# Rotary matmuls two steps behind their projection, with a ring of four product buffers

## The chip, the cores and the metric

The kernel runs on all 8 cores of one Trainium2 chip. Each core works on its own two sequences; nothing is exchanged. The metric is the device time in microseconds of the slowest core.

## The reference

A transformer layer in which attention and a gated feed-forward part stand side by side on one normalised input: 16 sequences of 2048 tokens, 1024 channels, 16 heads of 64.

```python
xn = layernorm(x)
K, Q, V = split(xn @ W_kqv.T);  Q = rope(Q);  K = rope(K)
attn = softmax(causal(Q @ K.T / 8)) @ V @ W_o.T
xr = mu_r*xn + (1-mu_r)*shift(xn);  xk = mu_k*xn + (1-mu_k)*shift(xn)
ffn = sigmoid(xr @ W_r.T) * (relu(xk @ W_k.T)**2 @ W_v.T)
y = x + attn + ffn
```

`rope` turns each pair of channels by an angle that depends on the position: r1 = x1 cos - x2 sin, r2 = x1 sin + x2 cos.

## The kernel before

A core's two sequences are cut into eight blocks of 512 tokens. Block b has J = b mod 4, and its queries look at J + 1 chunks of 512 keys. The program runs over steps; a block has 64 of them (step g belongs to block g // 64). Every engine's program is written by a loop over the steps, so the order on each engine is fixed by hand, and the engines meet at semaphores.

In each step TensorE computes one unit of scores (128 queries of one head against all keys so far), a part of the product of probabilities and V ("PV", `pv`, L643, for a set of units that is some steps old), and one "filler". A filler is one 128x512 result of a projection: K, Q or V, output O, the feed-forward's r, k and v, or the sums s and q for the norm. `fillers` (L132) lays down a table FILL with a step for each; AT tells which filler a step has. Fillers of K 4 to 7 stand at steps 0 to 3 of a block, Q 4 to 7 at steps 14 to 18, K 0 to 3 and Q 0 to 3 of the next block at steps 40 to 43 and 53 to 56.

PSUM has eight banks. In blocks with J of 0 or 1 the scores use banks 0 to 3, PV bank 6, and the fillers go round banks 4, 5 and 7. In blocks with J of 2 or 3 the scores need banks 0 to 5, and all fillers have bank 7 alone (`fill_banks`, L182).

A K or Q projection needs the rotary step. It goes through four members:

1. the filler itself on TensorE (L595, eight matmuls),
2. two products on VectorE with the maps of sine and cosine into a pair of buffers in the tile `rt` (`take`, L748 and L749 for K, L752 and L753 for Q),
3. two matmuls on TensorE, with the identity and with a swap matrix, that add the two products (`rope`, L605 and L606), into the bank in which the projection stood,
4. a copy by ScalarE into `ktil` or `q` (`rope_out`, L915).

`rope(i)` stands one step behind the filler, behind the scores and PV of that step and ahead of its filler. The ring of product buffers has two places. `wait_bank` (L537) lets a filler start only when the last user of its bank is out: for K and Q that is the copy (semaphore a_rope), for others VectorE's or ScalarE's evacuation. With J of 3 a unit's scores come in two pairs of chunks: the first at the head of the step, the second between the two halves of the filler (L691 to L693).

On VectorE a step has the row maximum of its unit (L797; with J of 3 L802 and L807), the normalised PV result (L834), then `take` of the step's filler, and small work. On ScalarE it has the exponentials of its unit (L877; with J of 3 L881 and L883), then `rope_out` of the step's own filler, then the evacuation of the next step's filler if it is V, r or k. The exponentials release the score banks. SyncE's queue holds the transposes of the probabilities (L407), weight reloads (L382) and weight stores (L386); GpSimd's queue holds the first loads of the weights with a cast (L444), the load of x (L451), the residual and the store of y.

Of the kernel before, what the change touches and what calls it, by code (L numbers as in the profile page):

```python
# [226 lines left out]
def last_on_bank(bank, i):  # L227

    for k in range(i - 1, -1, -1):
        if BANK[k] == bank:  # L230
            return k
    return -1
# [14 lines left out]
def build_program():  # L247
# [68 lines left out]
    by_sin = [rt[:][:, 1024 * i:1024 * i + 512] for i in range(2)]  # L316
    by_cos = [rt[:][:, 1024 * i + 512:1024 * i + 1024] for i in range(2)]
# [218 lines left out]
    def tensor(e):  # L536
        def wait_bank(i):  # L537

            k = last_on_bank(BANK[i], i)
            if k >= 0 and FILL[k][1] in "KQ":  # L540
                e.wait_ge(a_rope, rope_count(k))
            elif k >= 0:
                e.wait_ge(a_fl if by_act(FILL[k][1]) else v_fl, evac_count(k))
# [56 lines left out]
        def rope(i):  # L600
            R = rope_count(i)
            e.wait_ge(v_fl, evac_count(i))
            if R == 1:
                e.wait_ge(g_init, 9)
            e.matmul(bank(BANK[i]), ident[:], by_cos[R % 2], start=True, stop=False)  # L605
            e.matmul(bank(BANK[i]), swap[:], by_sin[R % 2], start=False, stop=True).then_inc(p_rope, 1)  # L606

# [17 lines left out]
        def score_wait(b, u, part):  # L625
# [6 lines left out]
            elif b:  # L632
                early = (1, 1, 0, 0)[k] if J == 0 else (2, 0)[k] if J == 1 else 0 if J == 2 else (1, 0, 0)[k]
                e.wait_ge(a_exp, pb - early)
                if J == 2 and k == 1:
                    end = max(i for i, f in enumerate(FILL) if f[0] < 64 * b)
                    for bk in (4, 5):
                        i = last_on_bank(bk, end + 1)
                        if FILL[i][1] in "KQ":
                            e.wait_ge(a_rope, rope_count(i))  # L640
                        e.wait_ge(a_fl if by_act(FILL[i][1]) else v_fl, evac_count(i))
# [26 lines left out]
        for g in range(FIRST, LAST):  # L668
# [3 lines left out]
            if live:  # L672
# [9 lines left out]
                else:  # L682
                    scores(b, u, (0, 1), 2 * (2 * u % 3))
            for S in range(len(SETS)):
                if PVS[S] <= g < PVS[S] + DUR[SETS[S][0] % NJ]:
                    pv(S, g - PVS[S])
            if g - 1 in AT and FILL[AT[g - 1]][1] in "KQ":
                rope(AT[g - 1])
            if g in AT:
                filler(AT[g], 0)  # L690
            if live and J == 3:  # L691
                score_wait(b, u, 1)
                scores(b, u, (2, 3), 2 * ((2 * u + 1) % 3))  # L693
            if g in AT:
# [3 lines left out]
    def vector(e):  # L698
# [25 lines left out]
        def take(i):  # L724
# [5 lines left out]
            if kind in "KQ":  # L730
                if n % 4 == 0:
                    e.wait_ge(d_map, 16 * (b + 1))
                if rope_count(i) > 2:
                    e.wait_ge(p_rope, rope_count(i) - 2)
# [11 lines left out]
            elif kind == "K":  # L746
                R = rope_count(i) % 2
                e.tensor_tensor(out=by_sin[R], in0=src, in1=smap, op=OP.mult)  # L748
                e.tensor_tensor(out=by_cos[R], in0=src, in1=cmap, op=OP.mult).then_inc(v_fl, 1)  # L749
            elif kind == "Q":  # L750
                R = rope_count(i) % 2
# [258 lines left out]
```

## Time and profile before

| | us |
|---|---|
| median of 3 runs | 2107.33 |
| lowest and highest run | 2064.03, 2130.61 |
| profiled execution | 2046.41 |
| its span, on the slowest core | 2044.8 |
| spans of the eight cores | 1996.7 to 2044.8 |
| TensorE busy | 1581.3 (77%) |
| VectorE busy | 1208.2 (59%) |
| ScalarE busy | 865.6 (42%) |
| GpSimd busy | 291.4 (14%) |

PE is TensorE, DVE VectorE, ACT ScalarE, POOL GpSimd and SP SyncE. The span runs from a core's first to its last instruction. In the trace the blocks begin at 77.2, 255.0, 473.4, 729.0, 1063.1, 1238.9, 1457.1 and 1713.5 us, each with the first score matmul of its first unit. PEclk is the share of full speed that was granted to TensorE; DMA share is the mean busy share of the core's 16 DMA engines and can pass 1 where packets of several queues overlap.

### The profile page before, as it was taken

The numbers are of one execution on the slowest core, as the hardware profiler recorded it, in microseconds if no ns is written. First come the engines' busy times: TensorE is split into PE (matmuls) and PEld (weight loads), VectorE is DVE, ScalarE is ACT, GpSimd is POOL, SyncE is SP. The second block draws the span as 40 slices with busy tenths as digits, with TensorE's granted clock in tenths as the row PEclk, the third lists the DMA queues.
The fourth block names the chain that finished last, engine by engine and source line by source line (L and its number), as shares of the span: only waits on it lengthen the run. The fifth ranks groups of instructions, "written<-read, shape, count | busy, mean of one in ns | idle before, by whom it ended". The sixth has DMA issues, their size and how long they took to land.

```text
span 2044.8 us, 31967 instructions; the slowest of 8 cores (1996.7 to 2044.8 us)
## 1 busy us (share of the span) xinstructions
PE 1581.3 (77%) x8832; PEld 683.1 (33%) x8832; DVE 1208.2 (59%) x1746; ACT 865.6 (42%) x1632; POOL 291.4 (14%) x362
## 2 busy tenths in 40 slices
PE   3667877886888868787768987888788887877784
PEld 1323432342333423232324333334243342323332
DVE  3436565656566667476565646565664766765662
ACT  0233343443445436354433433444343543545651
POOL 3115011400031000030000400040001300001100
PEclk8998999897899979888879998999798997988877
DMA  8799899866898878876784747897779886778885
GB/s 142 114 158 189 170 149 209 173 151 119 165 224 159 155 133 173 188 155 139 149 149 114 202 123 111 156 213 155 135 154 217 169 156 135 155 162 178 156 149 113
DMA packets 684810, 323.02 MB, mean 158 GB/s; under 512 B 613968, under 2 KB 650848, under 8 KB 683616
## 3 DMA queue, kind: packets, MB, share of 16 engines
q1 hardware_dynamic: 643712, 272.72, 65.9%
q0 software_dynamic: 40928, 48.25, 15.3%
q8 instruction: 80, 1.31, 0.3%
q14 instruction: 90, 0.74, 0.1%
HBM read 169.88 MB, written 31.46 MB: 98 GB/s over the span
## 4 chain that ended last, share of the span: by engine, by line
PE 49%; DVE 12%; DMA 11%; issue 11%; SPq 8%; ACT 6%; POOL 2%; DVEq 0%; ACTq 0%; POOLq 0%
PE ps L595 26%; PE ps L616 7%; DMA pt<-pbuf 7%; SPq L407 6%; PE ps L583 6%; PE ps L662 4%; PE ps L605 2%; DMA xn<-x 2%; DVE nm L797 2%; DVE rt L749 1%; DVE rt L753 1%; POOL f L458 1%; DVE xn L717 1%; PE ps L606 1%; ACT pbuf L883 1%
## 5 line engine op out<-in xcount | busy, mean ns | idle before, releaser
L877 ACT ACTIVATE pbuf<-ps,nm 128x128 bf16<-128x128 f32 (+11 forms) x384 | 365.2, 952 | 327.6 <-DVE nm L797 252.5
L797 DVE TENSOR_REDUCE nm<-ps 128x1 f32<-128x128 f32 (+11 forms) x384 | 388.4, 1016 | 170.4 <-PE ps L621 168.3
L616 PE MATMUL ps<-ktil,q 64*128 64x512 bf16 (+3 forms) x1280 | 367.5, 374 | 106.9 <-ACT pbuf L877 64.2
L595 PE MATMUL ps<-f,wbuf 128*128 128x512 bf16 x1536 | 396.1, 398 | 26.4 <-ACT tmp L902 9.4
L595 PE MATMUL ps<-xn,wbuf 128*128 128x512 bf16 x1024 | 303.4, 443 | 72.8 <-ACT ktil L915 33.2
L807 DVE TENSOR_SCALAR_CACHE_REDUCE ps<-ps,nm 128x640 f32<-128x640 f32 (+3 forms) x128 | 139.8, 1093 | 180.7 <-PE ps L621 177.3
L467 POOL CAST rb<-rec 128x256 bf16<-128x256 f32 (+1 forms) x96 | 49.4, 514 | 1316.4 <-DVE rec L823 1316.4
L881 ACT ACTIVATE pbuf<-ps,nm 128x1024 bf16<-128x1024 f32 x128 | 142.5, 1113 | 220.8 <-DVE ps L807 207.1
L662 PE MATMUL ps<-pt,vtok 128*64 128x256 bf16 (+2 forms) x2048 | 180.3, 309 | 70.1 <-DMA pt<-pbuf 60.8
L616 PEld LDWEIGHTS ps<-ktil,q 64*128 64x128 bf16 x1280 | 83.0, 96 | 390.9 <-issue 377.1
L595 PEld LDWEIGHTS ps<-f,wbuf 128*128 128x128 bf16 x1536 | 135.5, 100 | 211.6 <-issue 81.5
L595 PEld LDWEIGHTS ps<-xn,wbuf 128*128 128x128 bf16 x1024 | 102.4, 108 | 236.7 <-issue 163.0
L802 DVE TENSOR_REDUCE nm<-ps 128x1 f32<-128x1024 f32 x128 | 156.0, 1219 | 10.5 <-PE ps L616 10.2
L662 PEld LDWEIGHTS ps<-pt,vtok 128*64 128x64 bf16 x2048 | 106.8, 119 | 119.9 <-issue 105.7
L595 PE MATMUL ps<-attn,wbuf 128*128 128x512 bf16 x512 | 127.1, 389 | 21.5 <-DVE f L758 11.5
L605 PE MATMUL ps<-rt,ident 128*128 128x512 bf16 x128 | 51.2, 400 | 112.1 <-DVE rt L749 57.7
L583 PE MATMUL ps<-wbuf,xn 128*128 128x256 bf16 x1024 | 125.4, 274 | 7.6 <-ACT ktil L915 4.4
L883 ACT ACTIVATE pbuf<-ps,nm 128x640 bf16<-128x640 f32 (+3 forms) x128 | 121.3, 947 | 0.0
L620 PE MATMUL ps<-mtile,sel 64*128 64x128 bf16 x512 | 114.4, 225 | 0.0
L748 DVE TENSOR_TENSOR rt<-ps,mapblk 128x512 bf16<-128x512 f32 x64 | 44.2, 691 | 115.6 <-PE ps L595 115.6
L915 ACT ACTIVATE ktil<-ps 128x512 bf16<-128x512 f32 x64 | 38.1, 596 | 162.8 <-PE ps L606 162.8
L583 PEld LDWEIGHTS ps<-wbuf,xn 128*128 128x128 bf16 x1024 | 95.0, 98 | 31.6 <-issue 17.4
(69 smaller groups left out, 1493.9 us busy)
## 6 DMA issues: line engine op xcount, KB each, us to landing
wbuf<-wtmp SPq DMA_DIRECT2D x196, 512.0 KB, 4.2
y<-f POOLq DMA_DIRECT2D x8, 2048.0 KB, 10.2
wtmp<-wbuf SPq DMA_DIRECT2D x28, 512.0 KB, 6.4
xn<-x POOLq DMA_DIRECT2D x8, 1024.0 KB, 12.2
pt<-pbuf SPq DMA_TRANSPOSE x512, 4.1
f<-x POOLq DMA_DIRECT2D x16, 512.0 KB, 11.9
wbuf<-wkqvt POOLq DMA_DIRECT2D x12, 512.0 KB, 10.2
mapblk<-ropemaps SPq DMA_DIRECT2D x8, 512.0 KB, 7.7
```

Of the source, the lines that this page charges most:

```text
L407: e.dma_start_transpose(out=pt_set(b, s)[:, j, 0:kext // 128, 128 * tl:128 * tl + 128], in_=p_slot(b, u)[:, 0:kext]).then_inc(d_p[U % 6], 16)
L583: mm = e.matmul(out[:, 256 * half:256 * half + 256], xn3[:, ci, 1 + 128 * tt:129 + 128 * tt], wb[:, ci, :], start=(ci == 0), stop=(ci == C ...
L595: mm = e.matmul(out, wb[:, ci, 128 * fc2:128 * fc2 + 128], rhs, start=(ci == 0), stop=(ci == CH - 1))
L616: mm = e.matmul(ps[:, co:co + N], qs, kt3[r:r + 64, h // 2, 512 * chn:512 * chn + N], start=True, stop=not D)
L620: e.matmul(ps[:, c:c + 128], sel[r:r + 64, 64:192], mtile[r:r + 64, 64:192], start=False, stop=False)
L662: mm = e.matmul(ps[64 * j:64 * j + 64, 512 * 6 + qs:512 * 6 + qh], vt3[:, kti, 64 * (h0 + j):64 * (h0 + j) + 64], pt_set(b, s)[:, j, kti, ...
L797: e.tensor_reduce(out=nm[:, u:u + 1], in_=ps[:, co:co + kext], axis=AX.X, op=OP.max, negate=True).then_inc(v_max, 1)
L802: e.tensor_reduce(out=nm0[:, u:u + 1], in_=ps[:, c0:c0 + 1024], axis=AX.X, op=OP.max, negate=True).then_inc(v_max, 1)
L807: e.tensor_scalar(out=ps[:, c1:c1 + k1], in0=ps[:, c1:c1 + k1], scalar1=-1.0, scalar2=nm0[:, u:u + 1], op0=OP.mult, op1=OP.min, accum_out= ...
L877: e.activation(P[:, 0:kext], ps[:, co:co + kext], AF.Exp, bias=nm[:, u:u + 1], scale=1.0, accum_out=l0[:, u:u + 1]).then_inc(a_exp, 1)
L881: e.activation(P[:, 0:1024], ps[:, c0:c0 + 1024], AF.Exp, bias=nm[:, u:u + 1], scale=1.0, accum_out=l0[:, u:u + 1]).then_inc(a_exp, 1)
L883: e.activation(P[:, 1024:kext], ps[:, c1:c1 + k1], AF.Exp, bias=nm[:, u:u + 1], scale=-1.0, accum_out=l1[:, u:u + 1]).then_inc(a_exp, 1)
```

## The change

The rotary pair of filler i moves from one step behind the filler to two (`rope_step`), and inside the step from behind PV to the place right behind the scores. The copy on ScalarE moves one step with it. The product ring has four places instead of two, cut from the same tile. The wait for a bank is now found from a list of all uses, fillers and rotary results: where a filler has used the bank since, the rotary pair waits for its evacuation too (`wait_use`), as an older result shares the bank with it. In steps of J = 3 with a rotary pair the filler's first half moves behind the second pair of score chunks, so that the filler stands in one piece.

```diff
+def rope_step(i):
+    return FILL[i][0] + 2
+ROPE_AT = {rope_step(i): i for i in ROPES}
+USES = sorted([(FILL[i][0], 1, i) for i in range(len(FILL))] + [(rope_step(i), 0, i) for i in ROPES])
+def use_before(bank, g, is_filler):
+    for st, what, i in reversed(USES):
+        if (st, what) < (g, is_filler) and BANK[i] == bank:
+            return what, i
+    return None
...
+        def wait_use(bk, g, is_filler):
+            use = use_before(bk, g, is_filler)
...
+            what, k = use
+            if what == 0:
+                e.wait_ge(a_rope, rope_count(k))
+            else:
+                e.wait_ge(a_fl if by_act(FILL[k][1]) else v_fl, evac_count(k))
         def wait_bank(i):
-            k = last_on_bank(BANK[i], i)
-            if k >= 0 and FILL[k][1] in "KQ":
-                e.wait_ge(a_rope, rope_count(k))
-            elif k >= 0:
-                e.wait_ge(a_fl if by_act(FILL[k][1]) else v_fl, evac_count(k))
+            wait_use(BANK[i], FILL[i][0], 1)
...
         def rope(i):
             R = rope_count(i)
             e.wait_ge(v_fl, evac_count(i))
+            wait_use(BANK[i], rope_step(i), 0)
...
-            e.matmul(bank(BANK[i]), ident[:], by_cos[R % 2], start=True, stop=False)
-            e.matmul(bank(BANK[i]), swap[:], by_sin[R % 2], start=False, stop=True).then_inc(p_rope, 1)
+            e.matmul(bank(BANK[i]), ident[:], by_cos[R % 4], start=True, stop=False)
+            e.matmul(bank(BANK[i]), swap[:], by_sin[R % 4], start=False, stop=True).then_inc(p_rope, 1)
...
                     scores(b, u, (0, 1), 2 * (2 * u % 3))
+            if g in ROPE_AT:
+                rope(ROPE_AT[g])
             for S in range(len(SETS)):
                 if PVS[S] <= g < PVS[S] + DUR[SETS[S][0] % NJ]:
                     pv(S, g - PVS[S])
-            if g - 1 in AT and FILL[AT[g - 1]][1] in "KQ":
-                rope(AT[g - 1])
-            if g in AT:
+            late = g in ROPE_AT and live and J == 3
+            if g in AT and not late:
                 filler(AT[g], 0)
             if live and J == 3:
                 score_wait(b, u, 1)
                 scores(b, u, (2, 3), 2 * ((2 * u + 1) % 3))
+            if g in AT and late:
+                filler(AT[g], 0)
...
-                if rope_count(i) > 2:
-                    e.wait_ge(p_rope, rope_count(i) - 2)
+                if rope_count(i) > 4:
+                    e.wait_ge(p_rope, rope_count(i) - 4)
...
-            if g in AT and FILL[AT[g]][1] in "KQ":
-                rope_out(AT[g])
+            if g + 1 in ROPE_AT:
+                rope_out(ROPE_AT[g + 1])
```

In the rows below L605 and L606 (L620 and L621 in the changed kernel) are the rotary pair, L616 (L631) a chunk of scores and the two rows behind some of them its causal mask, L662 (L673) is PV, and L595 (L609) the matmuls of a filler. The semaphore v_fl tells of VectorE's product or evacuation, a_rope of ScalarE's copy, a_exp of the exponentials.

TensorE in block 0 (one chunk), steps 53 to 55, where the first Q projections of block 1 stand, before:

```order
L595 MATMUL ps<-xn,wbuf 128x512 [waits a_fl,v_ln,d_w1]
L595 MATMUL ps<-xn,wbuf 128x512 x7
L616 MATMUL ps<-ktil,q 128x512 [waits a_exp]
L620 MATMUL ps<-mtile,sel 128x128
L621 MATMUL ps<-mtile,sel 128x64
L605 MATMUL ps<-rt,ident 128x512 [waits v_fl]
L606 MATMUL ps<-rt,swap 128x512
L595 MATMUL ps<-xn,wbuf 128x512 [waits v_fl,v_ln]
```

The same place now:

```order
L609 MATMUL ps<-xn,wbuf 128x512 [waits a_fl,v_ln,d_w1]
L609 MATMUL ps<-xn,wbuf 128x512 x7
L631 MATMUL ps<-ktil,q 128x512 [waits a_exp]
L635 MATMUL ps<-mtile,sel 128x128
L636 MATMUL ps<-mtile,sel 128x64
L609 MATMUL ps<-xn,wbuf 128x512 [waits v_fl,v_ln]
L609 MATMUL ps<-xn,wbuf 128x512 x7
L631 MATMUL ps<-ktil,q 128x512 [waits a_exp]
L635 MATMUL ps<-mtile,sel 128x128
L636 MATMUL ps<-mtile,sel 128x64
L620 MATMUL ps<-rt,ident 128x512 [waits v_fl]
L621 MATMUL ps<-rt,swap 128x512
```

The second projection now stands between the first one and its rotary pair.

TensorE in block 3 (four chunks), step 55, in the run of Q projections of block 4, before:

```order
L616 MATMUL ps<-ktil,q 128x512 [waits a_exp]
L616 MATMUL ps<-ktil,q 128x512
L662 MATMUL ps<-pt,vtok 64x256 x12
L662 MATMUL ps<-pt,vtok 64x128 x2
L605 MATMUL ps<-rt,ident 128x512 [waits v_fl]
L606 MATMUL ps<-rt,swap 128x512
L595 MATMUL ps<-xn,wbuf 128x512 [waits a_rope,v_ln,d_w1]
L595 MATMUL ps<-xn,wbuf 128x512 x3
L616 MATMUL ps<-ktil,q 128x512 [waits a_exp]
L616 MATMUL ps<-ktil,q 128x512
L620 MATMUL ps<-mtile,sel 128x128
L621 MATMUL ps<-mtile,sel 128x64
```

The same step now:

```order
L631 MATMUL ps<-ktil,q 128x512 [waits a_exp]
L631 MATMUL ps<-ktil,q 128x512
L620 MATMUL ps<-rt,ident 128x512 [waits v_fl]
L621 MATMUL ps<-rt,swap 128x512
L673 MATMUL ps<-pt,vtok 64x256 x12
L673 MATMUL ps<-pt,vtok 64x128 x2
L631 MATMUL ps<-ktil,q 128x512 [waits a_exp]
L631 MATMUL ps<-ktil,q 128x512
L635 MATMUL ps<-mtile,sel 128x128
L636 MATMUL ps<-mtile,sel 128x64
L609 MATMUL ps<-xn,wbuf 128x512 [waits a_rope,v_ln,d_w1]
L609 MATMUL ps<-xn,wbuf 128x512 x7
```

The rotary pair is ahead of PV, and PV and the second pair of score chunks stand between it and the filler that waits for its copy. The wait of L620 on v_fl here is for the product of step 54's filler, the newer one.

## Rows read from the trace of the kernel before

**Rows 1.** Spans and mean granted TensorE clock: the slowest and the shortest core.
```profile
core 0: 2044.8 us, clock 0.892
...
core 6: 1996.7 us, clock 0.904
```

**Rows 2.** The page's groups: busy us, mean ns, idle us before, what ended it.
```profile
L595 PE MATMUL ps<-xn,wbuf 128*128 128x512 bf16 x1024 | 303.4, 443 | 72.8 <-ACT ktil L915 33.2
...
L605 PE MATMUL ps<-rt,ident 128*128 128x512 bf16 x128 | 51.2, 400 | 112.1 <-DVE rt L749 57.7
```

**Rows 3.** Windows of blocks 0, 1, 4 and 5: us, busy by engine, PEclk, DMA share, GB/s.
```profile
77.20:255.00 177.80, 130.65 (x737) 59.06 (x737) 94.11 (x166) 61.03 (x169) 42.24 (x47) 0.91 0.97 162
255.00:473.40 218.40, 171.12 (x945) 74.74 (x945) 134.79 (x181) 91.63 (x176) 36.36 (x41) 0.94 0.93 167
...
1063.10:1238.90 175.80, 149.85 (x833) 67.18 (x834) 91.14 (x167) 61.16 (x170) 32.47 (x36) 0.93 0.59 146
1238.90:1457.10 218.20, 175.45 (x944) 75.20 (x945) 134.10 (x181) 91.74 (x176) 33.20 (x37) 0.91 0.85 160
```

**Rows 4.** Timeline of block 4, step 55: start, us, instruction, idle before it.
```profile
1216.00 1.91 PE L595 MATMUL ps<-xn,wbuf 128*128 128x512 bf16 x8
...
1218.01 0.69 DVE L752 SCALAR_TENSOR_TENSOR rt<-ps,mapblk 128x512 bf16<-128x512 f32 x1 [1.99 <-PE ps L595]
...
1218.62 0.68 DVE L753 SCALAR_TENSOR_TENSOR rt<-ps,mapblk 128x512 bf16<-128x512 f32 x1
...
1219.45 0.38 PE L605 MATMUL ps<-rt,ident 128*128 128x512 bf16 x1 [1.14 <-DVE rt L753]
...
1219.93 1.91 PE L595 MATMUL ps<-xn,wbuf 128*128 128x512 bf16 x8
```

**Rows 5.** Timeline of block 6, steps 42 and 43 (three chunks).
```profile
1631.01 3.49 PE L595 MATMUL ps<-xn,wbuf 128*128 128x512 bf16 x8 [1.08 <-ACT ktil L915]
...
1634.60 0.69 DVE L748 TENSOR_TENSOR rt<-ps,mapblk 128x512 bf16<-128x512 f32 x1 [3.96 <-PE ps L595]
...
1635.19 0.84 PE L662 MATMUL ps<-pt,vtok 128*64 128x256 bf16 x12
...
1636.04 0.38 PE L605 MATMUL ps<-rt,ident 128*128 128x512 bf16 x1
...
1636.73 0.60 ACT L915 ACTIVATE ktil<-ps 128x512 bf16<-128x512 f32 x1 [4.57 <-PE ps L606]
...
1637.74 1.91 PE L595 MATMUL ps<-xn,wbuf 128*128 128x512 bf16 x8 [1.11 <-ACT ktil L915]
```

**Rows 6.** Timeline of block 7, steps 3 and 4 (four chunks).
```profile
1740.60 1.03 PE L595 MATMUL ps<-xn,wbuf 128*128 128x512 bf16 x4 [0.94 <-ACT ktil L915]
...
1741.57 0.49 PE L616 MATMUL ps<-ktil,q 64*128 64x512 bf16 x2
...
1742.08 1.04 PE L595 MATMUL ps<-xn,wbuf 128*128 128x512 bf16 x4
...
1743.59 0.79 PE L662 MATMUL ps<-pt,vtok 128*64 128x256 bf16 x12
...
1746.46 1.03 PE L583 MATMUL ps<-wbuf,xn 128*128 128x256 bf16 x8 [1.15 <-ACT ktil L915]
```

**Rows 7.** TensorE's waits in blocks 4 and 5: us in total, times, longest.
```profile
PE ps L605 <- DVE rt L749: 17.0, 14, 5.2
PE ps L605 <- DVE rt L753: 15.8, 16, 1.2
```

**Rows 8.** The same from the start to 140.9 us (block 0, step 26).
```profile
PE ps L605 <- DVE rt L749: 14.4, 8, 4.5
...
PE ps L605 <- DVE rt L753: 10.8, 8, 1.5
```

**Rows 9.** The same from 140.9 us to the end of block 1.
```profile
PE ps L572 <- DMA xn<-x: 17.4, 1, 17.4
PE ps L662 <- DMA pt<-pbuf: 13.4, 1, 13.4
PE ps L605 <- DVE rt L753: 11.5, 12, 1.4
PE ps L605 <- DVE rt L749: 11.1, 11, 1.4
```

**Rows 10.** Timeline of block 2's first steps: ScalarE's exponentials and the second filler.
```profile
482.68 1.22 ACT L877 ACTIVATE pbuf<-ps,nm 128x1152 bf16<-128x1152 f32 x1 [9.42 <-DMA pt<-pbuf]
...
484.73 3.32 PE L595 MATMUL ps<-xn,wbuf 128*128 128x512 bf16 x8 [4.71 <-ACT ktil L915]
```

More of the change, by code:

```diff
@@ L224, in rope_count @@
     return ROPES.index(i) + 1
[L227 to L232, printed above, removed]
+def rope_step(i):
[7 more added lines that the diff above has]
+    return None
 def sq_step(b, c):
@@ L315, in build_program @@
     f33 = f3[:].rearrange("p (c t) -> p c t", c=CH)
-    by_sin = [rt[:][:, 1024 * i:1024 * i + 512] for i in range(2)]
-    by_cos = [rt[:][:, 1024 * i + 512:1024 * i + 1024] for i in range(2)]
+    by_sin = [rt[:][:, 1024 * i:1024 * i + 512] for i in range(4)]
+    by_cos = [rt[:][:, 1024 * i + 512:1024 * i + 1024] for i in range(4)]
     rtw = rt[:].bitcast(F32)
@@ L536, in tensor @@
     def tensor(e):
-        def wait_bank(i):
-            k = last_on_bank(BANK[i], i)
-            if k >= 0 and FILL[k][1] in "KQ":
-                e.wait_ge(a_rope, rope_count(k))
-            elif k >= 0:
-                e.wait_ge(a_fl if by_act(FILL[k][1]) else v_fl, evac_count(k))
+        def wait_use(bk, g, is_filler):
+            use = use_before(bk, g, is_filler)
+            if use is None:
+                return
+            what, k = use
[3 more added lines that the diff above has]
+                e.wait_ge(a_fl if by_act(FILL[k][1]) else v_fl, evac_count(k))
+        def wait_bank(i):
+            wait_use(BANK[i], FILL[i][0], 1)
             if BANK[i] < 6 and FILL[i][0] >= 64 * NBLK:
@@ L635, in score_wait @@
                 if J == 2 and k == 1:
-                    end = max(i for i, f in enumerate(FILL) if f[0] < 64 * b)
                     for bk in (4, 5):
[L638 to L641, printed above, removed]
+                        wait_use(bk, 64 * b, 0)
         def pv(S, part):
@@ L746, in take @@
             elif kind == "K":
-                R = rope_count(i) % 2
+                R = rope_count(i) % 4
                 e.tensor_tensor(out=by_sin[R], in0=src, in1=smap, op=OP.mult)
@@ L750, in take @@
             elif kind == "Q":
-                R = rope_count(i) % 2
+                R = rope_count(i) % 4
                 e.scalar_tensor_tensor(out=by_sin[R], in0=src, scalar=0.125, in1=smap, op0=OP.mult, op1=OP.mult)
```

## The prediction

> **What bounds the kernel now.** I read the spans of the cores first, then the page's groups of instructions, then TensorE's waits stretch by stretch, and last the timeline of three single steps. The profiled execution took 2046.41 us, 1.6 us more than its span of 2044.8 us [rows 1]. The eight cores lie within 2.5%, so one core can be read for all.
>
> The groups [rows 2] show the wait that the change is about. TensorE sat idle for 112.1 us before its 128 rotary pairs, always for VectorE's products. It sat idle for another 72.8 us before the matmuls that follow on xn, mostly for ScalarE's copy of the rotary result. Together that is 185 us in a span that TensorE sets nearly everywhere else.
>
> The windows by block [rows 3] tell where DMA is near its limit. DMA share is 0.97 in block 0 and 0.93 in block 1, against 0.59 in block 4 and 0.85 in block 5. A microsecond won on TensorE in blocks 0 and 1 can therefore be given back to a transfer.
>
> The timelines show two different cases. In the blocks with one or two chunks of keys, fillers rotate over banks 4, 5 and 7. There [rows 4] VectorE starts its first product at the filler's end, finishes the second 1.3 us later, and TensorE stands 1.14 us before the rotary matmul. The next filler starts right behind the rotary pair, so the product is the only wait: a step takes 3.9 us (1216.00 to 1219.93), and without the wait 2.8.
>
> In the blocks with three or four chunks every filler and every rotary result uses bank 7. There [rows 5, 6] a closed loop runs: filler, product, rotary pair, ScalarE's copy, next filler. In the three-chunk step [rows 5] the product begins at 1634.60, the rotary matmul at 1636.04, the copy at 1636.73 and the next filler at 1637.74, that is 3.14 us from product to filler. The PV matmuls of that step (0.84 us) lie inside this and cost nothing.
>
> **The change part by part.**
>
> *Nothing is added in work.* The 128 rotary pairs, products and copies stay; their order and the waits change. The product ring grows from two to four within a tile that is already there. No DMA is added. What is queued behind each is the same engine's next step.
>
> *One and two chunks, and the lead-in.* The rotary pair now stands one filler later. A filler of 1.91 us [rows 4] covers the 1.3 us product and its signal, and its bank comes round only three fillers later, so the copy is covered too. The whole wait before the rotary matmul can go. Late next is VectorE: in these blocks it works 52% to 62% of the time [rows 3], but at each block's start it is behind with mixes, which is why the longest rotary wait is 5.2 us [rows 7].
>
> - Blocks 4 and 5 together wait 17.0 + 15.8 = 32.8 us [rows 7]. Of this I leave 5.8 at the block starts, where VectorE is the bound: 27 us won. Bounds 15 and 33.
> - Lead-in and the first half of block 0: 14.4 + 10.8 = 25.2 us of waits [rows 8]. Two or three of the sixteen stay, 4 us. But at the end of this stretch TensorE stands 17.4 us for the load of the next x [rows 9], behind GpSimd's queue of weight loads and stores at a DMA share of 0.97. That wait ends when the transfer ends, so most of an early arrival is only waited longer. I take 7 us of 21. Bounds 0 and 21.
> - The rest of block 0 and block 1: 11.5 + 11.1 = 22.6 us [rows 9]. There is one more DMA wait in block 1, of 13.4 us on the transposes [rows 9], with the share at 0.93. I take 15. Bounds 5 and 23.
>
> *Three chunks.* The new order is scores, rotary pair of the filler before last, PV, filler. The rotary pair now also waits for the filler just before it to leave bank 7, which is that filler's product. So the loop reads: filler, its product, the older rotary pair, its copy, next filler. It has the same four members and the same 3.14 us [rows 5]. PV moves from before the rotary pair to behind it and is hidden in either place. A run of four projections gains at its first pair (the second filler waits for a product of 1.4 us and no copy) and loses the same at its end, where the first two fillers behind the run now each meet the shared bank. I put these steps at nothing, bounds -10 and +15.
>
> One case is better. At the start of block 2 ScalarE stands 9.42 us for a transpose, with the rotary copy queued behind it, and the second filler waits 4.71 us [rows 10]. Blocks 3, 6 and 7 have the same order, and I treat them alike. That filler no longer needs the copy; only the third does. I take 1.5 us of each such wait, and 6 us for the four. Bounds 0 and 12.
>
> *Four chunks.* Here the late pair of score chunks stood in the middle of the filler. It now stands ahead of it in steps with a rotary pair, between the pair and the filler that waits for the copy. In [rows 6] the loop from one filler's first half (1740.60) to the next (1746.46) is 5.86 us. Of this the late chunks take 0.5 us (1741.57 to 1742.08), and PV 0.8 us hides part of the product. Now the late chunks run inside the wait for the copy (1.15 us). That is worth 0.5 us at each of 24 projections, so 12 us, less 4 us because the products no longer overlap PV. With 1 us at each of the six run starts on top, 14 us. Bounds -10 and +30.
>
> The sum is 27 + 7 + 15 + 0 + 6 + 14 = 69 us off 2046.4, so a profiled execution of 1977 us.
>
> The median of the runs shown, 2107.33 us, lies 61 us above the profiled execution, their lowest, 2064.03 us, 18 us above. I add 21 us, what the fast end of the runs lies above the profiled one, and name 1998 us as the time.
>
> *The clock.* The granted clock over the span is 0.892 [rows 1]. That is 2 x 0.108 x 2044.8 = 442 us at 1.2 GHz and the rest at 2.4 GHz. Eight filler matmuls last 3.49 us at the lower level and 1.91 us at the upper [rows 5]. I count nothing for it in the sum, because the loop of the three-chunk steps, where the low stretches are, keeps its idle time. The Trainium skill ("TensorE: Matmul & The Clock Gate", section "What's actually happening") says that the throttled state is the default and that activity releases it. By that rule the denser one- and two-chunk steps would also gain at the lower level. The trace shows these steps mostly at the upper level already [rows 3], 0.91 to 0.94, so by the trace the rule has little to work on there.
>
> **The rivals.**
>
> *DMA takes the gain back.* For it: shares near 1 in blocks 0 and 1, waits of 17.4 and 13.4 us on transfers [rows 9]. Against: block 4 at 0.59 has room. Then the first two blocks give nothing, block 5 half of its 11 us, and the four-chunk blocks nothing: 16 + 6 + 6 = 28 us won, 2018 us profiled, 2039 us timed.
>
> *The clock rises with the density.* If the four-chunk steps lose their waits and twelve fillers more run at the upper level, 12 x 1.6 = 19 us come on top: 1958 us profiled, 1979 us timed. The rule of the skill named above would be behind it. Against: the loop in three-chunk blocks is as long as before.
>
> *Slower: the older result blocks the shared bank.* The place is bank 7 in blocks 2, 3, 6 and 7, 56 rotary pairs. The rotary pair now heads the step and waits for the newest product before PV may start, while before 0.8 us of PV lay in front of it. If ScalarE's copy then comes behind a whole softmax unit (1.3 us or more) and does not hide PV, each of the 56 costs 0.8 + 1.0 us more, 101 us. Against 49 us won in the other blocks that is 2098 us profiled, 2119 us timed. It decides from 49 / 56 = 0.9 us per pair on. Against it: the copy already waits for TensorE and not for ScalarE's own work in [rows 5, 6].
>
> *The change does not do what it says.* If VectorE and not the place of the rotary pair set the one-chunk step, the wait would only move to the scores. VectorE's idle time of 1.99 us before the product [rows 4] speaks against it.
>
> **How the numbers follow.** The forecast of 1998 us gets 0.60, DMA taking it back 0.18, the clock rising 0.12, slower 0.10. The range goes from 1948 to 2068 us: the lower end is the clock rival with the upper bounds of half the terms, the upper end passes DMA's rival. A measurement of this kernel can tell about 2%, 41 us. The forecast wins 69, and 0.04 of its 0.60 falls short of 41; DMA's rival is within 2%, and so is 0.04 of the slower one's 0.10. Faster by over 2% gets 0.56 + 0.12 = 0.68, within 2% gets 0.04 + 0.18 + 0.04 = 0.26, slower 0.06.
>
> **What would show it.** TensorE's idle time before the rotary matmul should fall from 112.1 us to some 60. In blocks 2, 3, 6 and 7, where it is 112.1 - 32.8 - 25.2 - 22.6 = 31.5 us now, it should grow, since PV no longer covers the product there; elsewhere some 10 should be left. Blocks 4 and 5 should be some 16 and 11 us shorter, and the waits on ScalarE's copy in blocks 2 and 6 about as long as before. A step with a rotary pair in block 4 should take 2.6 to 2.8 us. The forecast is wrong if the waits for x in block 0 or for transposes in block 1 grow by what the rotary waits lose, or if three-chunk steps become longer than 5.1 us at the upper clock.

## The result, and the profile after

| | us |
|---|---|
| before, median of 5 runs (lowest, highest) | 2064.03 (2056.41, 2130.61) |
| changed, median of 5 runs (lowest, highest) | 1952.51 (1944.60, 1976.94) |
| ratio, undisturbed runs | 0.9476, 95% interval 0.9433 to 0.9520 |
| profiled execution, before and changed | 2046.41, 1944.60 |

The medians take in every execution; the ratio here, and those of the experiments, leave out executions in which the cores of a die ran at a lower granted clock than the others.

The changed kernel is 5.2% faster, by 0.0524 x 2064 = 108 us. The forecast of 1998 us had 69 us. It had the direction and the main mechanism; its size was a third too small.

I read core 1 of the changed kernel here. Its span is close to the slowest and its matmul records are complete. The spans:

```profile
core 1: 1939.4 us, clock 0.902
...
core 6: 1943.1 us, clock 0.896
```

The groups of core 1 that answer to [rows 2]; L620 is the rotary matmul and L609 the filler now:

```profile
L609 PE MATMUL ps<-xn,wbuf 128*128 128x512 bf16 x1024 | 282.6, 422 | 52.8 <-DVE xn L734 11.5 <-DVE rt L763 9.4 <-ACT q L929 9.1
L620 PE MATMUL ps<-rt,ident 128*128 128x512 bf16 x128 | 50.7, 396 | 43.2 <-DVE rt L763 21.2 <-DVE rt L767 18.6 <-DVE f L770 1.6
```

The idle time before the rotary pair fell from 112.1 to 43.2 us, that before the projections from 72.8 to 52.8. Together they lost 89 us against core 0 of [rows 2]; against core 1 of the kernel before, which had 106.6 and 82.0 us, they lost 93. The windows of blocks 0, 1, 4 and 5, against [rows 3]:

```profile
63.90:225.80 161.90, 134.25 (x737) 59.97 (x736) 95.04 (x165) 61.56 (x169) 41.22 (x47) 0.91 1.07 179
225.80:442.10 216.30, 173.87 (x944) 75.08 (x944) 134.19 (x181) 92.97 (x176) 35.88 (x41) 0.91 1.01 173
...
1007.40:1164.80 157.40, 147.57 (x832) 66.91 (x833) 90.77 (x167) 62.18 (x170) 32.91 (x36) 0.95 0.69 163
1164.80:1360.60 195.80, 170.77 (x944) 74.30 (x945) 134.33 (x181) 92.97 (x176) 33.16 (x37) 0.95 0.88 178
```

In block 4 TensorE is busy 147.6 of 157.4 us, where it was 149.9 of 175.8. Block 1 hardly moved on this core, at a DMA share of 1.01.

Two windows over the whole span of core 1, before and changed, show that TensorE's busy time (the first number behind the length) fell too, for the same 8832 matmuls:

```profile
0.00:2034.90 2034.90, 1578.33 (x8832) 684.07 (x8832) 1209.53 (x1746) 865.94 (x1632) 288.30 (x362) 0.90 0.83 159
```

```profile
0.00:1939.40 1939.40, 1559.12 (x8832) 684.24 (x8832) 1210.15 (x1746) 870.45 (x1632) 289.32 (x362) 0.90 0.86 167
```

The section on the prediction comes back to this.

One step is too little to judge a block by, and cores differ by some us. The table below takes the start of each block at its first row maximum on VectorE and gives the mean over the eight cores, from the profiled execution of each kernel. The last column is the mean span.

```
                 lead   b0     b1     b2     b3     b4     b5     b6     b7     span
before           82.4   173.7  213.2  253.9  331.5  182.3  210.1  255.5  330.9  2033.5
changed          69.2   159.2  206.8  251.0  315.3  163.6  193.7  250.6  325.6  1934.9
changed again    69.0   159.9  203.0  251.3  314.5  162.6  193.0  250.0  322.8  1926.1
1 far, wide      69.6   158.3  202.3  256.9  327.0  165.2  194.6  252.7  331.5  1958.2
2 far, narrow    82.1   173.7  216.4  252.3  315.3  182.7  209.4  250.7  325.7  2008.4
3 far at start   69.1   168.9  216.8  255.9  329.2  182.7  207.7  251.2  331.9  2013.4
4 ring of two    69.4   157.6  202.7  250.3  316.8  165.5  192.9  249.7  323.0  1928.0
5 halves         69.9   158.7  205.4  248.8  327.4  165.0  193.0  250.8  334.2  1953.4
6 behind PV      70.4   160.6  204.9  252.5  312.5  162.6  193.0  250.8  326.2  1933.5
7 near, piece    69.6   159.5  203.5  257.7  311.0  164.6  195.6  257.2  324.9  1943.4
8 short, narrow  69.4   158.8  205.9  241.0  304.5  165.1  192.9  238.5  323.0  1899.0
9 short, wide    69.0   155.9  204.1  254.5  315.0  163.6  193.3  249.3  325.6  1930.4
10 all in piece  69.2   158.7  203.4  252.1  313.6  164.7  193.0  249.5  334.2  1938.4
11 near, all     69.5   159.5  201.5  252.3  319.7  163.2  192.4  250.4  336.6  1945.1
```

"Wide" means the lead-in and blocks 0, 1, 4 and 5, where fillers have three banks; "narrow" means blocks 2, 3, 6 and 7, where bank 7 is shared. "Far" is two steps behind, "near" one. Kernels that treat a block alike agree on it within some 6 us, which is the noise of a row.

In the changed kernel the wide stretches lost 13.2 + 14.5 + 6.4 + 18.7 + 16.4 = 69 us and the narrow blocks 2.9 + 16.2 + 4.9 + 5.3 = 29 us. Read down a column, the kernels with one order agree better than one row can tell: block 1 takes 213.2 to 216.8 us with the near pair and 201.5 to 206.8 with the far one.

The step of block 4 that answers to [rows 4], from the timeline of core 1:

```profile
1144.46 1.92 PE L609 MATMUL ps<-xn,wbuf 128*128 128x512 bf16 x8
1144.84 0.68 DVE L767 SCALAR_TENSOR_TENSOR rt<-ps,mapblk 128x512 bf16<-128x512 f32 x1
...
1146.31 0.39 PE L631 MATMUL ps<-ktil,q 64*128 64x512 bf16 x1
1146.48 0.69 DVE L766 SCALAR_TENSOR_TENSOR rt<-ps,mapblk 128x512 bf16<-128x512 f32 x1 [0.37 <-PE ps L609]
...
1146.71 0.39 PE L620 MATMUL ps<-rt,ident 128*128 128x512 bf16 x1
...
1147.16 1.91 PE L609 MATMUL ps<-xn,wbuf 128*128 128x512 bf16 x8
```

The rotary matmul has no idle time in brackets: its product ended at 1145.52, 1.2 us before it, while the next filler ran. The newer projection's product begins at 1146.48 beside it. From filler to filler it is 2.70 us, where it was 3.93. That is the whole 1.14 us wait of [rows 4] and a little more. In blocks 4 and 5 the rotary waits of [rows 7], 32.8 us on core 0, are 3.6 us on core 1 (means over the cores: 32.2 and 4.2):

```profile
PE ps L620 <- DVE rt L763: 2.1, 1, 2.1
...
PE ps L620 <- DVE rt L767: 1.5, 2, 1.2
```

The three-chunk step with PV in block 6, against [rows 5]:

```profile
1528.89 0.69 DVE L762 TENSOR_TENSOR rt<-ps,mapblk 128x512 bf16<-128x512 f32 x1 [2.51 <-PE ps L609]
...
1530.33 0.38 PE L620 MATMUL ps<-rt,ident 128*128 128x512 bf16 x1 [0.81 <-DVE rt L763]
...
1530.98 0.85 PE L673 MATMUL ps<-pt,vtok 128*64 128x256 bf16 x12
1531.02 0.60 ACT L929 ACTIVATE ktil<-ps 128x512 bf16<-128x512 f32 x1 [3.12 <-PE ps L621]
...
1531.87 1.91 PE L609 MATMUL ps<-xn,wbuf 128*128 128x512 bf16 x8
```

From product to next filler it is 2.98 us against 3.14. TensorE's wait moved from ahead of the filler to ahead of the rotary pair, and PV from one side of the pair to the other; the loop is nearly as long.

The four-chunk step of block 3, against [rows 6]:

```profile
967.41 1.92 PE L609 MATMUL ps<-xn,wbuf 128*128 128x512 bf16 x8
967.67 1.29 DVE L821 TENSOR_SCALAR_CACHE_REDUCE ps<-ps,nm 128x1024 f32<-128x1024 f32 x1 [1.25 <-PE ps L636]
969.44 0.69 DVE L766 SCALAR_TENSOR_TENSOR rt<-ps,mapblk 128x512 bf16<-128x512 f32 x1 [0.41 <-PE ps L609]
...
970.87 0.38 PE L620 MATMUL ps<-rt,ident 128*128 128x512 bf16 x1 [1.01 <-DVE rt L767]
...
971.39 0.44 PE L631 MATMUL ps<-ktil,q 64*128 64x512 bf16 x2
971.56 0.60 ACT L929 ACTIVATE q<-ps 128x512 bf16<-128x512 f32 x1
...
972.41 1.91 PE L609 MATMUL ps<-xn,wbuf 128*128 128x512 bf16 x8 [0.48 <-ACT q L929]
```

The filler stands in one piece. The second row maximum (L821) runs beside it, and the next score pair runs inside the wait for the copy, of which 0.48 us is left. From filler to filler it is 5.00 us, where [rows 6] had 5.86 in another block and with PV in the step; experiments 5 and 7 compare the orders in block 3 itself.

### The profile page after: what moved, and what is told of

It reads as the page before. It is cut to its first block, busy times and chain, and to the rows that moved or that the text cites. A ratio compares the mean times of both kernels' runs of the same rounds, so it can differ in the third digit from the quotient of the medians.

```text
span 1943.1 us, 31951 instructions; the slowest of 8 cores (1921.5 to 1943.1 us)
## 1 busy us (share of the span) xinstructions
PE 1543.3 (79%) x8690; PEld 685.4 (35%) x8832; DVE 1211.0 (62%) x1746; ACT 870.8 (45%) x1632; POOL 292.0 (15%) x362
## 4 chain that ended last, share of the span: by engine, by line
PE 49%; DMA 12%; issue 12%; DVE 11%; SPq 8%; ACT 6%; POOL 2%; DVEq 0%; another core or an unknown queue 0%; ACTq 0%; POOLq 0%
PE ps L609 25%; PE ps L631 8%; DMA pt<-pbuf 6%; PE ps L597 6%; SPq L415 6%; PE ps L673 5%; DVE nm L811 2%; DMA xn<-x 2%; DMA wtmp<-wbuf 2%; POOL f L466 2%; PE ps L620 2%; ACT pbuf L891 2%; DVE ps L821 1%; ACT pbuf L895 1%; DVE xn L731 1%
## 5 line engine op out<-in xcount | busy, mean ns | idle before, releaser
L631 PE MATMUL ps<-ktil,q 64*128 64x512 bf16 (+3 forms) x1280 | 367.0, 374 | 130.6 <-ACT pbuf L891 81.2
L609 PE MATMUL ps<-f,wbuf 128*128 128x512 bf16 x1469 | 386.1, 401 | 34.6 <-ACT tmp L916 9.8
L609 PE MATMUL ps<-xn,wbuf 128*128 128x512 bf16 x985 | 282.1, 432 | 59.7 <-DVE xn L734 11.5
L673 PE MATMUL ps<-pt,vtok 128*64 128x256 bf16 (+2 forms) x2048 | 181.9, 311 | 59.5 <-DMA pt<-pbuf 49.7
L631 PEld LDWEIGHTS ps<-ktil,q 64*128 64x128 bf16 x1280 | 83.0, 95 | 406.7 <-issue 391.0
L821 DVE TENSOR_SCALAR_CACHE_REDUCE ps<-ps,nm 128x640 f32<-128x640 f32 (+3 forms) x128 | 139.8, 1093 | 131.3 <-PE ps L636 126.2
L609 PEld LDWEIGHTS ps<-f,wbuf 128*128 128x128 bf16 x1536 | 136.8, 101 | 213.2 <-issue 81.4
L609 PEld LDWEIGHTS ps<-xn,wbuf 128*128 128x128 bf16 x1024 | 100.9, 107 | 199.2 <-issue 118.7
L673 PEld LDWEIGHTS ps<-pt,vtok 128*64 128x64 bf16 x2048 | 108.7, 120 | 121.4 <-issue 110.0
L609 PE MATMUL ps<-attn,wbuf 128*128 128x512 bf16 x498 | 122.6, 386 | 19.1 <-DVE f L772 9.2
L897 ACT ACTIVATE pbuf<-ps,nm 128x640 bf16<-128x640 f32 (+3 forms) x128 | 121.3, 947 | 0.0
L636 PE MATMUL ps<-mtile,sel 64*128 64x64 bf16 x512 | 99.2, 195 | 0.0
L784 DVE SCALAR_TENSOR_TENSOR f<-f,mu2s,xn 128x512 bf16<-128x512 bf16 x128 | 92.5, 745 | 0.0
L766 DVE SCALAR_TENSOR_TENSOR rt<-ps,mapblk 128x512 bf16<-128x512 f32 x64 | 44.3, 692 | 77.2 <-PE ps L609 77.0
## 6 DMA issues: line engine op xcount, KB each, us to landing
xn<-x POOLq DMA_DIRECT2D x8, 1024.0 KB, 12.9
```

The lines of the kernel that those rows point to most:

```text
L609: mm = e.matmul(out, wb[:, ci, 128 * fc2:128 * fc2 + 128], rhs, start=(ci == 0), stop=(ci == CH - 1))
L631: mm = e.matmul(ps[:, co:co + N], qs, kt3[r:r + 64, h // 2, 512 * chn:512 * chn + N], start=True, stop=not D)
L673: mm = e.matmul(ps[64 * j:64 * j + 64, 512 * 6 + qs:512 * 6 + qh], vt3[:, kti, 64 * (h0 + j):64 * (h0 + j) + 64], pt_set(b, s)[:, j, kti, ...
L821: e.tensor_scalar(out=ps[:, c1:c1 + k1], in0=ps[:, c1:c1 + k1], scalar1=-1.0, scalar2=nm0[:, u:u + 1], op0=OP.mult, op1=OP.min, accum_out= ...
L897: e.activation(P[:, 1024:kext], ps[:, c1:c1 + k1], AF.Exp, bias=nm[:, u:u + 1], scale=-1.0, accum_out=l1[:, u:u + 1]).then_inc(a_exp, 1)
```

## The experiments

Theory A, formed from the table above: in the wide stretches a filler covers the product, and DMA takes back little; in the narrow blocks the distance hardly matters, since filler, product, pair and copy are a loop on one bank. Theory B was the prediction's caution: DMA holds the early blocks, so more of the gain must come from the narrow blocks and the clock. All ratios are to the kernel before, on the same chip.

### 1. Two steps behind only where fillers have three banks

```diff
 def rope_step(i):
-    return FILL[i][0] + 2
+    g = FILL[i][0]
+    return g + (2 if g < 0 or g // 64 % NJ < 2 else 1)
...
-            late = g in ROPE_AT and live and J == 3
+            late = False
```

A pair one step behind stands behind PV again, as before.

> The rotary pair stands two steps behind only where fillers have three banks (lead-in, blocks 0, 1, 4, 5); in blocks 2, 3, 6 and 7 it stands where it stood before, and the filler keeps its halves. Theory A (the gain is the product wait that a filler now covers, and DMA hands little of it back): the five stretches that were 13, 15, 6, 19 and 16 us shorter in the changed kernel (means over the cores) are as short here, so some 69 us under the kernel before, a ratio of 0.966; the other blocks within 4 us of before. Theory B (the early blocks are held by DMA, and a good part of the 98 us comes from the blocks with the shared bank and from the clock): under 45 us, a ratio over 0.978.

Measured: 1978.38 us, ratio 0.9632 (0.9581 to 0.9682). The wide stretches are as short as in the changed kernel, the narrow blocks within 5 us of before. Theory A holds: this part alone is worth 76 us, where it asked for 69.

### 2. The complement

```diff
 def rope_step(i):
-    return FILL[i][0] + 2
+    g = FILL[i][0]
+    return g + (2 if not (g < 0 or g // 64 % NJ < 2) else 1)
```

The pairs one step behind stand behind PV here too.

> The complement: two steps behind, ahead of PV, and the filler in one piece, only in blocks 2, 3, 6 and 7. Theory A: what those blocks won in the changed kernel, 3 + 16 + 5 + 5 = 29 us, a ratio of 0.986, and the two parts add up to the whole within 8 us. Theory B: 45 us or more, a ratio under 0.978. If the parts help each other (over the clock or a queue), their sum falls short of the whole by more than 10 us.

Measured: 2029.19 us, ratio 0.9870 (0.9816 to 0.9924), 27 us. The two parts make 0.0368 + 0.0130 = 0.0498 against 0.0524 for the whole. They add up within their intervals, so there is no sign that one feeds the other; a share of under some 15 us could not be seen.

### 3. Two steps behind only up to step 26 of block 0

```diff
+    return g + (2 if g < 27 else 1)
...
+            late = False
```

The later pairs stand behind PV, as before.

> Two steps behind only for the sixteen rotary pairs up to step 26 of block 0. They wait 25 us before. My prediction let DMA keep 14 of the 21 us won there: then 7 us under the kernel before, a ratio of 0.997. Theory A (the transfers are issued earlier too, since their issue waits for TensorE): the waits for x in block 0 do not grow, and 18 to 22 us are won, a ratio of 0.990.

Measured: 2037.72 us, ratio 0.9890 (0.9849 to 0.9931), 23 us, by the interval 14 to 31. The lead-in is 13.3 us shorter and block 0 4.8 us. The waits of TensorE up to 121 us on core 1:

```profile
PE ps L587 <- DMA xn<-x: 14.1, 1, 14.1
...
PE ps L621 <- DVE rt L767: 2.3, 1, 2.3
...
PE ps L621 <- DVE rt L771: 1.7, 2, 1.2
```

Of the rotary waits, 25.2 us in [rows 8] and 25.0 on core 1 before, 4.0 are left. The 14.1 us are the wait for the first x, at the kernel's start; it was 15.7 us on this core before. Why the second load of x (17.4 us in [rows 9]) does not eat the gain shows in GpSimd's timeline on core 1. The load of x is issued there at, before and changed:

```profile
134.28 0.87 POOL L451 DMA_DIRECT2D xn<-x  x1
```

```profile
117.22 0.87 POOL L459 DMA_DIRECT2D xn<-x  x1
```

It goes out 17.1 us earlier, and in this experiment 19.0 us earlier, at 115.33. Ahead of it stand weight loads that wait for their slots. Two of them before the change:

```profile
89.00 0.87 POOL L444 DMA_DIRECT2D wbuf<-wkqvt  x1 [12.31 <-PE ps L595]
...
130.63 0.90 POOL L444 DMA_DIRECT2D wbuf<-wkt  x1 [10.36 <-DMA wtmp<-wbuf]
```

Up to 103 us the last thing such a load waited for was TensorE's use of the slot. From there on it was mostly the store of the slot's weights, which stands between the transposes in SyncE's queue and so keeps step with the units. Both come earlier when TensorE's steps do. A faster TensorE thus pulls its own transfers forward, even at a DMA share near 1. TensorE's wait for the second x on core 1 did not grow, before and changed:

```profile
PE ps L572 <- DMA xn<-x: 14.8, 1, 14.8
```

```profile
PE ps L586 <- DMA xn<-x: 13.4, 1, 13.4
```

In block 1 a part goes back to DMA. Its rotary waits before the change, on core 1:

```profile
PE ps L605 <- DVE rt L753: 7.4, 8, 1.4
PE ps L605 <- DVE rt L749: 5.5, 7, 1.1
```

These are 12.9 us. ScalarE's waits for the transposes in the same block were the first row before and are the second in the changed kernel:

```profile
ACT pbuf L877 <- DMA pt<-pbuf: 13.9, 2, 9.2
```

```profile
ACT pbuf L891 <- DMA pt<-pbuf: 28.7, 4, 16.6
```

On this core the whole gain went into them. As means over the cores, 12.8 us of rotary waits went from block 1, and the waits for transposes rose from 14.8 to 22.0 us (17.6 in the repeated run below); the block became 6.4 us shorter (10.2). The eleven kernels with the far pair there average 204.0 us and the three others 215.5, so most of the 12.8 us arrive, but not in every execution.

### 4. The ring of two

```diff
-                if rope_count(i) > 4:
-                    e.wait_ge(p_rope, rope_count(i) - 4)
+                if rope_count(i) > 2:
+                    e.wait_ge(p_rope, rope_count(i) - 2)
```

and all buffer numbers modulo 2 again.

> The changed kernel with the old ring of two product buffers. The pair of filler i-2 stands ahead of filler i on TensorE, so its buffer is read out before the product of filler i can begin. Theory A: the ring adds nothing, same time as the changed kernel within 0.4%, a ratio to the kernel before of 0.948. Rival (the ring of four is what lets VectorE run ahead): TensorE's rotary waits come back in part, 20 us or more slower than the changed kernel, a ratio over 0.957.

Measured: 1955.79 us, ratio 0.9502 (0.9447 to 0.9558), the same as the changed kernel within the intervals. The larger ring buys nothing that can be seen.

### The changed kernel again, beside the next three

> The changed kernel once more, on the same chip as the next three, as their reference: 0.948 of the kernel before.

Measured: 1946.60 us, ratio 0.9475 (0.9421 to 0.9529).

### 5. The filler in halves again

```diff
-            late = g in ROPE_AT and live and J == 3
+            late = False
```

> The changed kernel, but with four chunks the filler keeps its first half ahead of the second pair of score chunks. Theory A (with four chunks the gain comes from the score chunks running inside the wait for the copy): blocks 3 and 7 lose 0.5 us at each of 24 projections, 12 us, a ratio to the kernel before of 0.954. Rival (the gain there comes from the rotary pair's place ahead of PV): no difference, 0.948.

Measured: 1980.01 us, ratio 0.9636 (0.9600 to 0.9672), 33 us slower than the changed kernel, where I expected 12. Blocks 3 and 7 go back to 327.4 and 334.2 us, as long as they were before the change; that is 24 of the 33 us. The step with PV of block 3 on core 1:

```profile
953.48 1.05 PE L609 MATMUL ps<-xn,wbuf 128*128 128x512 bf16 x4
...
955.08 1.04 PE L609 MATMUL ps<-xn,wbuf 128*128 128x512 bf16 x4
955.34 1.29 DVE L821 TENSOR_SCALAR_CACHE_REDUCE ps<-ps,nm 128x1024 f32<-128x1024 f32 x1 [1.30 <-PE ps L636]
...
956.55 0.69 DVE L766 SCALAR_TENSOR_TENSOR rt<-ps,mapblk 128x512 bf16<-128x512 f32 x1
...
957.89 1.11 ACT L897 ACTIVATE pbuf<-ps,nm 128x1024 bf16<-128x1024 f32 x1
...
957.98 0.38 PE L620 MATMUL ps<-rt,ident 128*128 128x512 bf16 x1 [1.32 <-DVE rt L767]
...
958.98 0.59 ACT L929 ACTIVATE q<-ps 128x512 bf16<-128x512 f32 x1
...
959.93 1.03 PE L609 MATMUL ps<-xn,wbuf 128*128 128x512 bf16 x4 [0.53 <-ACT q L929]
```

The second row maximum can begin only at 955.34, behind a score pair in the middle of the filler. It holds VectorE until 956.55, after the filler's end, and the product waits for it. The whole loop is 6.45 us, where the step of the changed kernel shown above has 5.00. Of the 1.45 us, 0.7 are the filler (2.64 us from its start to its end, against 1.92), 0.3 the product's later start behind the maximum, and 0.3 the copy, which stands behind the second exponential (L897) and begins 1.00 us after the rotary matmul, against 0.69. The piece order earns by all three, and my 0.5 us had only the first. That is one step; over blocks 3 and 7 it is 24 us at 24 projections, so 1.0 us each. About half of these 24 us are idle time of TensorE. The rest is longer busy time, at a mean granted clock of 0.898 over all cores of the profiled execution, against 0.905 for the changed kernel beside it.

### 6. The pair behind PV

```diff
-            if g in ROPE_AT:
-                rope(ROPE_AT[g])
             for S in range(len(SETS)):
                 if PVS[S] <= g < PVS[S] + DUR[SETS[S][0] % NJ]:
                     pv(S, g - PVS[S])
+            if g in ROPE_AT:
+                rope(ROPE_AT[g])
```

> The changed kernel with the rotary pair behind PV instead of ahead of it. Theory A (product, pair, copy and filler are one loop with three and four chunks, and PV is covered on either side of the pair): same within 0.3%, 0.948. Rival of my prediction (ahead of PV the pair exposes the product wait that PV covered): this one is faster, by 0.8 us in 28 steps, 22 us, 0.937. A third way: PV ahead of the pair delays it where nothing was waited for, 28 x 0.4 = 11 us slower, 0.953.

Measured: 1948.38 us, ratio 0.9489 (0.9444 to 0.9534). No difference, as the loop theory says. The third way that I had named, 11 us slower, lies just inside the interval, but blocks 2, 3, 6 and 7 together take 1142.0 us, against 1142.5 and 1138.6 in the two executions of the changed kernel. The place ahead of PV neither exposes nor saves anything that can be seen. The slower rival of the prediction falls with it.

### 7. One step behind in the narrow blocks, but the filler in one piece

The edit of experiment 1 to `rope_step` and its PV order, with `late` as in the changed kernel.

> Two steps behind only in the lead-in and blocks 0, 1, 4 and 5; in the others one step behind and behind PV as before, but with four chunks the filler stands in one piece behind the second pair of score chunks. Theory A: that piece of the change alone brings blocks 3 and 7 most of their 21 us, so 69 + 15 = 84 us or more under the kernel before, a ratio of 0.959 to 0.950. Rival (the distance of two steps is what counts there): as the first experiment, 0.966.

Measured: 1967.05 us, ratio 0.9577 (0.9507 to 0.9646). Blocks 3 and 7 take 311.0 and 324.9 us, at least as short as in the changed kernel, while 2 and 6 stay at their old length. The step with PV of block 3 on core 1:

```profile
965.65 1.91 PE L610 MATMUL ps<-xn,wbuf 128*128 128x512 bf16 x8 [0.42 <-ACT q L933]
...
967.66 0.69 DVE L770 SCALAR_TENSOR_TENSOR rt<-ps,mapblk 128x512 bf16<-128x512 f32 x1 [0.86 <-PE ps L610]
...
969.21 0.38 PE L621 MATMUL ps<-rt,ident 128*128 128x512 bf16 x1 [0.29 <-DVE rt L771]
...
970.85 1.91 PE L610 MATMUL ps<-xn,wbuf 128*128 128x512 bf16 x8 [0.43 <-ACT q L933]
```

Here the product begins 0.1 us behind the filler, since no maximum stands in its way, and the loop is 5.20 us. With four chunks the order of filler and score pair is the gain: experiment 5 has the two steps without it and keeps nothing there, this one has it without the two steps and keeps all. As a whole the kernel is 21 us slower than the changed one beside it, and blocks 2 and 6 make 14 of these.

### 8 and 9. A product shorter by 0.6 us

```diff
+                if not (st >= 0 and st // 64 % NJ >= 2):
-                e.tensor_tensor(out=by_sin[R], in0=src, in1=smap, op=OP.mult)
+                    e.tensor_tensor(out=by_sin[R], in0=src, in1=smap, op=OP.mult)
```

The same for Q, and the swap matmul reads the cosine product there. The kernel leaves out the sine product and so does not compute the reference; TensorE's work stays the same. Experiment 9 has the condition the other way round.

> The changed kernel without the sine product of the projections in blocks 2, 3, 6 and 7 (the second rotary matmul reads the cosine product there): the product step is 0.6 us shorter. Loop theory (with the shared bank, product, pair, copy and filler follow each other, at either distance): each of 56 projections saves up to 0.6 us, so 20 to 34 us under the changed kernel; blocks 2 and 6 some 8 us shorter each. Rival (those blocks are set by the score chain or by DMA): under 10 us.

> The same omission for the other 72 projections (lead-in, blocks 0, 1, 4, 5). Theory: there the product is covered by a filler, so it costs nothing on TensorE; the changed kernel's time within 8 us, the little that is won at the block starts where VectorE is behind. Rival (VectorE now sets those steps): 0.6 us each, 43 us under the changed kernel.

Measured, in the narrow blocks: 1911.20 us, ratio 0.9326 (0.9242 to 0.9409), 31 us under the changed kernel. Blocks 2 and 6 are 10 and 12 us shorter, block 3 some 10, block 7, with 8 projections, 3 at most. In block 6 of core 1 the loop is 2.38 us from product to filler, 0.6 less than in the changed kernel:

```profile
1508.14 0.69 DVE L765 TENSOR_TENSOR rt<-ps,mapblk 128x512 bf16<-128x512 f32 x1 [2.44 <-PE ps L609]
...
1508.98 0.38 PE L620 MATMUL ps<-rt,ident 128*128 128x512 bf16 x1 [0.22 <-DVE rt L765]
...
1510.52 1.69 PE L609 MATMUL ps<-xn,wbuf 128*128 128x512 bf16 x7
```

In the wide stretches the median was 1969.35 us, and I give no ratio. I use the profiled execution alone: it took 1949.46 us, against 1944.60 and 1933.94 us for the changed kernel. Its wide stretches are each as long as theirs, within 4 us. A product that is cut by half in 72 places costs or saves nothing there: it is covered. This rests on one execution. In the narrow blocks the product still is on the path, with the pair at two steps.

### 10 and 11. Every four-chunk filler in one piece

```diff
-            late = g in ROPE_AT and live and J == 3
+            late = live and J == 3
```

Experiment 11 also puts the pair one step behind with four chunks.

> The changed kernel, and with four chunks every filler, not only those in rotary steps, stands in one piece behind the second pair of score chunks. The fillers there wait for evacuations of bank 7 some 0.5 to 1.0 us each, about 15 us in block 3 outside the rotary steps. If the score chunks can run inside those waits: 12 to 25 us under the changed kernel, ratio to before 0.938. Rival (the score chunks, earlier by half a filler, then wait for the exponentials that free their banks): no gain or a loss.

> Two steps behind in all blocks but those with four chunks, where the pair stands one step behind and behind PV as before; with four chunks every filler in one piece. If the order of score chunks and filler is the whole gain with four chunks, as the seventh experiment showed for rotary steps, then this equals the one before it within 8 us. If two steps help once the filler is in one piece, it is slower by more than that.

Measured: 1961.18 us, ratio 0.9546 (0.9504 to 0.9587), and 1969.78 us, ratio 0.9568 (0.9502 to 0.9634). Neither beats the changed kernel. Block 3 stays, block 7 becomes some 10 us longer. The traces show my rival for this, the score chunks that wait for the exponentials which free their banks. TensorE's waits for the first exponential of a four-chunk unit, on core 1 of the changed kernel and of experiment 10:

```profile
PE ps L631 <- ACT pbuf L895: 45.1, 41, 3.2
```

```profile
PE ps L631 <- ACT pbuf L895: 97.1, 79, 3.7
```

As means over the cores TensorE's waits for all exponentials rose from 19 to 44 us in block 3 and from 31 to 57 us in block 7. In block 3 other waits fell by most of that, in block 7 by less than half. No kernel that computes the reference beats the changed one.

## Why the prediction was right, and where it was too small

*The sum.* The median of 1952.51 us is 45 us under the forecast of 1998 us, inside the range but only 5 us from its lower end. 32 of the 45 us are in the sum: 1977 us for the profiled execution, which took 1944.60. The other 13 are in the 21 us that I added for what the timed runs lie above the profiled one; here it was 8.

*The clock.* This is the largest term that I had wrong: "I count nothing for it in the sum". TensorE does the same matmuls in both kernels, so a higher granted clock shows as less busy time. On the six cores of each kernel with complete matmul records the mean span fell from 2031.2 to 1932.8 us. Idle time of TensorE fell from 447.5 to 374.0 us, and its busy time for the same matmuls from 1583.7 to 1558.8 us (1552.3 in the repeated run). So waits gave 73 us, where the whole sum had 69, and shorter busy time gave 25 us, where it had nothing. The granted clock bears this out. By 2 x (1 - clock) x span, as a mean over the cores, the lower level took 437 us before and 382 us now. If TensorE was at work in all of the 56 us, the same work at twice the clock saves 28 us, by this estimate. A few of the 25 us may be the fillers that now stand in one piece, as two halves show 1.05 + 1.04 us and a whole one 1.91. Of the 29 us of the narrow blocks, 17 are shorter busy time.

The clock rival, which asked for 19 us, thus held beside the forecast and not against it. The granted clock rose in blocks 2 to 6 (block 3 from 0.858 to 0.880, block 4 from 0.935 to 0.954, block 6 from 0.915 to 0.936) and fell a little in blocks 0 and 1 (0.921 to 0.906, 0.926 to 0.919). In experiments 1, 2 and 8 the time at the lower level falls with the waits too: 404 and 395 us against 437, and 349 against 382. That the clock rose because the waits went fits this, but no run changes the one without the other.

That the waits came out so near to the 69 us is partly luck, since the terms below erred both ways.

*The product wait in blocks 4 and 5.* Right in mechanism (experiments 1 and 9). The term was 27 us; the blocks became 18.7 + 16.4 = 35 us shorter, of which 5 are shorter busy time. The part I had left for the block starts was not kept: some 4 us of rotary waits remain, not 5.8.

*The lead-in and the first half of block 0.* Here a step of the reasoning failed: "That wait ends when the transfer ends, so most of an early arrival is only waited longer". I took 7 us of 21, and experiment 3 measured 23 (the cores' mean span is 20 us shorter). The load of x was issued 17.1 us earlier, because the weight loads ahead of it wait for slots that come free with TensorE's steps. I had looked at the wait's end and the DMA share, and not at what released the issue.

*The rest of block 0 and block 1.* Lead-in, block 0 and block 1 together won 34 us (37 in the repeated run), where the two terms had 22. The DMA rival was right in part in block 1, where the waits for transposes took back 7 of 12.8 us in one execution and 3 in the other.

*Three chunks.* The loop stayed, as forecast, 2.98 against 3.14 us, and it is the bound there (experiment 8). The forecast was 0 us and 3 us at the block starts; the two blocks won 2.9 + 4.9 = 8 us, and 7 of these are shorter busy time. Kernels with the far pair there take 248.8 to 254.5 us in block 2, the others 253.9 to 257.7, so a gain of some 4 us a block is there and no more.

*Four chunks.* The terms had 14 us and 3 at the block starts; the two blocks won 21.5, of which 11 are waits and the rest is shorter busy time. The direction was right. The 0.5 us per projection was too small: experiment 5 gives 1.0, since I had seen the score pair leave the loop and neither the row maximum ahead of the product nor the exponential ahead of the copy. It does not need the pair two steps behind (experiment 7).

*The signs I had named.* Idle time before the rotary pair came to 43 us, not 60: in the narrow blocks PV's cover was hardly missed, and it grew there from 27 to 35 us as a mean over the cores, not to 50. The filler in block 4 came every 2.70 us, inside the 2.6 to 2.8, and a three-chunk step every 4.99 us (from 1526.88 to 1531.87), under the 5.1. The wait for x did not grow; the waits for transposes in block 1 did, by half of what the rotary waits lost in one execution, and on core 1 by all of it. One sign missed: the waits on ScalarE's copy in blocks 2 and 6 were to stay, and they fell from 17 and 18 us to 11 and 11. TensorE's waits for products there rose from some 7 to 12 us in each block. The idle time of the loop stayed nearly as long, but another member of it is now waited for.

*The slower rival* asked whether PV's cover would be missed. Experiment 6 settles it: same time with the pair on either side.

## What to carry to other kernels

Put an instruction that waits for another engine's result behind one more piece of independent work, and look where the result lands: with a rotation of banks the wait goes, on one shared bank it only moves within the loop. When judging whether a transfer will take a gain back, look at what released its issue, not only at how busy the queues are. When waits go, count TensorE's busy time as a term of its own: the same matmuls took 25 us less here, a quarter of the gain. And on an engine that serves several consumers in program order, ask which of its instructions stands ahead of the one that is waited for.

## What the runs showed that I had not expected

Up to step 26, at a DMA share of 0.97 in block 0, 21 us of waits were removed ahead of a 17.4 us wait for a transfer, and the whole kernel became 23 us shorter. A share near 1 did not mean that time won on TensorE was lost.

The omission of half of the product in 56 projections (experiment 8) also shortened TensorE's busy time, from 1558.8 to 1544.5 us, though TensorE's work did not change.
